# Edge stage of a four-layer graph network: compare rows and messages in PSUM, transposes through two banks, edges counted by TensorE

**Profile.** How to read it: one execution, slowest core, us unless ns; L and a number is a source line. 1 busy time by engine, 2 the same in 40 slices (tenths; PEclk the granted TensorE clock), 3 DMA queues, 4 the chain that set the end, 5 groups by cost and what they waited for, 6 DMA issues and landing times.

```text
span 4377.0 us, 80939 instructions
## 1 busy us (share of the span) xinstructions
PE 2661.3 (61%) x31311; PEld 2160.5 (49%) x31311; DVE 3094.8 (71%) x5877; ACT 1779.5 (41%) x3279; POOL 1973.2 (45%) x2034
## 2 busy tenths in 40 slices
PE   3555555555555555555556789666666666647693
PEld 2444444454454554444445445555565556534352
DVE  5888888888888887888876312677777777772405
ACT  1466556666566665666655000233333333320000
POOL 4777777777777777777771000111111111100000
PEclk9788888888788888888877899767667677668896
DMA  6565565654656656566445266233332333315551
GB/s 166 172 216 198 177 227 189 225 205 176 225 193 223 207 175 227 186 225 210 143 162 194 117 251 263 84 119 121 121 117 105 117 121 121 120 72 231 210 218 61
DMA packets 224920, 753.81 MB, mean 172 GB/s; under 512 B 68653, under 2 KB 82797, under 8 KB 218264
## 3 DMA queue, kind: packets, MB, share of 16 engines
q1 hardware_dynamic: 171736, 690.67, 43.0%
q0 software_dynamic: 52800, 57.90, 4.4%
HBM read 433.12 MB, written 315.25 MB: 171 GB/s over the span
## 4 chain that ended last, share of the span: by engine, by line
POOL 38%; PE 23%; DVE 19%; issue 14%; ACT 2%; DMA 1%; SPq 1%; POOLq 0%; ACTq 0%; DVEq 0%
POOL cells L2120 38%; PE ps L1394 12%; PE ps L1728 6%; DVE HK L1893 4%; DVE MB L1898 2%; ACT HK L1761 2%; PE ps L1710 1%; DVE SC L1847 1%; DVE SC L1851 1%; SPq L1981 1%; DVE QE L1883 1%; PE ps L1407 1%; PE ps L1286 1%; DMA RB<-cells 1%; DVE LQ L1885 1%
## 5 line engine op out<-in xcount | busy, mean ns | idle before, releaser
L2120 POOL DMA_INDIRECT cells<-rows,idx x1628 | 1764.8, 1084 | 551.7 <-issue 495.0
L2172 PE MATMUL ps<-hot,r_hot 128*128 128x256 fp8e4 x2450 | 445.7, 312 | 965.0 <-DVE hot L2399 938.8
L2275 ACT ACTIVATE TA<-ps 128x1024 fp8e4<-128x1024 f32 (+1 forms) x637 | 634.0, 995 | 847.6 <-PE ps L2172 825.2
L2172 PEld LDWEIGHTS ps<-hot,r_hot 128*128 128x128 fp8e4 x2450 | 212.5, 106 | 1110.4 <-DVE hot L2399 1076.5
L1812 POOL TENSOR_TENSOR step<-ext 50x129 f32<-50x129 f32 x49 | 20.6, 421 | 1338.3 <-ACT ext L1780 1338.3
L2398 DVE TENSOR_TENSOR r_hot<-iota_p,RB 128x512 fp8e4<-128x512 f32 (+1 forms) x637 | 423.0, 664 | 233.8 <-DMA RB<-cells 230.4
L1394 PE MATMUL ps<-AR,T 128*128 128x512 fp8e4 (+1 forms) x2744 | 532.5, 356 | 34.8 <-DVEq L1252 34.8
L2399 DVE TENSOR_TENSOR hot<-iota_p,RB 128x512 fp8e4<-128x512 f32 (+1 forms) x637 | 421.8, 662 | 0.0
L1394 PEld LDWEIGHTS ps<-AR,T 128*128 128x128 f16 x2744 | 270.8, 99 | 287.7 <-DVEq L1252 36.0
L1728 PE MATMUL ps<-MB,dh 128*128 128x136 f16 x2450 | 254.8, 296 | 188.1 <-DVE ZD L1902 188.1
L1680 PE MATMUL ps<-KN,rt 128*128 128x68 f16 x4900 | 247.5, 223 | 188.6 <-DMA rt<-r_turned 129.8
(11 more groups left out here) (268 smaller groups left out, 4548.3 us busy)
## 6 DMA issues: line engine op xcount, KB each, us to landing
AR<-adj SPq DMA_DIRECT2D x196, 800.0 KB, 9.8
cells<-empty SPq DMA_DIRECT2D x49, 1750.0 KB
RB<-cells SPq DMA_DIRECT2D x49, 1750.0 KB, 7.7
xe<-edge_attr SPq DMA_DIRECT2D x73, 704.0 KB
d_hots<-hot SPq DMA_DIRECT2D x49, 800.0 KB
r_turned<-TA SPq DMA_DIRECT2D x49, 800.0 KB
adj<-TA SPq DMA_DIRECT2D x49, 800.0 KB
d_turned<-TD SPq DMA_DIRECT2D x49, 800.0 KB
```

The lines of the kernel that those rows point to most:

```text
L2120: g.indirect_dma_start(out=cells, out_offset=bass.IndirectOffsetOnAxis(ap=idx[c % 4][0:m, u:u + 1], axis=0), in_=rows[c % 4][0:m, u, :], i ...
L2172: last = pe.matmul(ps_ta[:, k, :, :], r_hot[g % 3][:, k, :], ident_and(i % 2, t), start=True, stop=t < NB)
L2275: act.activation(TA[:, i % 2, :, t0 * P:(t0 + n) * P].rearrange("p k (t n) -> p t k n", n=P), ps_ta[:, 0:n, :, :], ACT.Copy, scale=ONE8, s ...
```

**Starting point.**

| | before |
|---|---|
| time, median of 3 (lowest to highest) | 4378.67 us (4364.08 to 4378.83) |
| the profiled execution, its own time | 4378.83 us |
| its span | 4377.0 us |
| granted TensorE clock, mean | 0.801 |
| busy, share of the span: PE / DVE / ACT / POOL | 61% / 71% / 41% / 45% |
| chain that ended last: POOL / PE / DVE / issue | 38% / 23% / 19% / 14% |

**Computes.**

```python
features = H[id_Xe[0]]                                   # gather by src
M_in = jnp.concatenate([features, Xe], axis=1)
Y = jax.nn.relu(M_in @ M_W.T + M_b)
Z = jax.ops.segment_sum(Y, id_Xe[1], num_segments=H.shape[0])   # scatter by dst
U_in = jnp.concatenate([H, Z], axis=1)
H_next = jax.nn.relu(U_in @ U_W.T + U_b)
```

**Change tried.** The row that the one-hots are compared with (`iota_p`, and `iota_q` from the third chunk on) is copied into PSUM and read there. The turned tiles of a unit no longer go through one bank pair and one bank for the destinations, each evicted once, but through two alternating banks in up to three fills (two tiles, two tiles, destinations), each evicted by itself. Edges per source block are counted by TensorE, by 22 matmuls with the triangle and 22 with a column of ones, and not by a reduction on VectorE; the running count is one row that VectorE copies. The mixed messages stay in PSUM, in place of the gathered ones, and mixing, relu and split are done for two units in one instruction. Scatter comes one step later.

```diff
-        q_cntf = sb("q_cntf", [P, NB])
-        q_cnt = sb("q_cnt", [P, NB], F16)
-        q_sum = [sb(f"q_sum{n}", [P, NB], F16) for n in range(2)]
+        taken = [sb(f"taken{n}", [P, NB]) for n in range(2)]
...
-        mt = [sb(f"mt{n}", [P, UNIT, D]) for n in range(3)]
-        Y = [sb(f"Y{n}", [P, UNIT, 2 * D + 1], F16) for n in range(3)]
+        Y = [sb(f"Y{n}", [P, 2 * UNIT, 2 * D + 1], F16) for n in range(3)]
...
-        ps_ta = ps[:, 3:5, :].rearrange("p b (t k n) -> p (b t) k n", k=2, n=P)
-        ps_gat = [ps[:, 5 + n, 0:UNIT * D].rearrange("p (t f) -> p t f", f=D) for n in range(2)]
+        ps_fill = [ps[:, 3 + n, :] for n in range(2)]
+        ps_gat = [ps[:, 5 + n, :].rearrange("p (t f) -> p t f", f=D) for n in range(2)]
         ps_z = ps[:, 7, 0:2 * D + 1]
         ps_x = ps[:, 1, 408:408 + NB]
-        ps_dt = ps[:, 2, :]
+
+        ps_taken = ps[0:1, 1, 408 + NB:408 + 2 * NB]
+        ps_iota_p, ps_iota_q = ps[:, 2, 0:P], ps[:, 2, P:P + NB]
...
-        STEPS = NU + 4
+        STEPS = NU + 5
+        PAIRED = -(-UNITS // 2)
...
+        FILL = {}
+        for g_ in range(NU):
+            for kind in (0, 1, 2):
+                if kind != 1 or unit(g_)[3] > 2:
+                    FILL[g_, kind] = len(FILL)
+
+        def turned_at(g):
+            return FILL[g, 1 if unit(g)[3] > 2 else 0] + 1
...
-                    sp.wait_ge(S("mixed"), UNITS * (i - 1))
+                    sp.wait_ge(S("mixed"), PAIRED * (i - 1))
...
-                pe.matmul(ps_x, tri16[:, :], q_cnt[:, :], start=True, stop=False)
-                pe.matmul(ps_x, ones16[:, :], q_sum[c % 2][:, :], start=False, stop=True).then_inc(S("before"), 1)
+                for dst, w in ((ps_x, tri16), (ps_taken, ones16)):
+                    for u in range(U):
+                        last = pe.matmul(dst, w[:, :], q_hot[:, u, :], start=u == 0, stop=c == 0 and u == U - 1)
+                    if c > 0:
+                        last = pe.matmul(dst, ones[0:1, 0:w.shape[1]], taken[c % 2][0:1, :], start=False, stop=True)
+                last.then_inc(S("before"), 1)
...
-            def turn_and_count(g):
+            def fill(g, kind):
                 i, u, t0, n = unit(g)
+                if (g, kind) not in FILL:
+                    return
+                f = FILL[g, kind]
                 pe.wait_ge(S("hots"), g + 1)
-                if g >= 1:
-                    pe.wait_ge(S("ta_kept"), g)
-                for k in range(n):
-                    t = t0 + k
-                    last = pe.matmul(ps_ta[:, k, :, :], r_hot[g % 3][:, k, :], ident_and(i % 2, t), start=True, stop=t < NB)
-                    if t == NB:
-                        last = pe.matmul(ps_ta[:, k, 1, :], ident8, ident8, start=False, stop=True)
-                last.then_inc(S("ta"), 1)
-
-            def turn_dst(g):
-                i, u, t0, n = unit(g)
-                pe.wait_ge(S("hots"), g + 1)
-                if g >= 1:
-                    pe.wait_ge(S("dt_kept"), g)
-                for k in range(n):
-                    last = pe.matmul(ps_dt[:, k * P:(k + 1) * P], d_hot[i % 2][:, t0 + k, :], ident8, start=True, stop=True)
-                last.then_inc(S("dt"), 1)
+                if f >= 2:
+                    pe.wait_ge(S("fill_kept"), f - 1)
+                if kind == 2:
+                    for k in range(n):
+                        last = pe.matmul(ps_fill[f % 2][:, k * P:(k + 1) * P], d_hot[i % 2][:, t0 + k, :], ident8, start=True, stop=True)
+                else:
+                    for k in fill_tiles(g, kind):
+                        t, at = t0 + k, 2 * P * (k % 2)
+                        last = pe.matmul(ps_fill[f % 2][:, at:at + 2 * P].rearrange("p (k n) -> p k n", k=2), r_hot[g % 3][:, k, :], ident_and(i % 2, t),
+                                         start=True, stop=t < NB)
+                        if t == NB:
+                            last = pe.matmul(ps_fill[f % 2][:, at + P:at + 2 * P], ident8, ident8, start=False, stop=True)
+                last.then_inc(S("filled"), 1)
...
-                pe.wait_ge(S("ta_kept"), g + 1)
-                if g >= 2:
-                    pe.wait_ge(S("mixed"), g - 1)
+                m = pair(g)[0]
+                pe.wait_ge(S("fill_kept"), turned_at(g))
+                if m >= 2:
+                    pe.wait_ge(S("split"), m - 1)
...
-                    turn_and_count(s)
+                    fill(s, 0)
+                    fill(s, 1)
                 if 0 <= s - 1 < NU:
                     gather(s - 1)
                 if s < NU:
-                    turn_dst(s)
-                if 0 <= s - 4 < NU:
-                    scatter(s - 4)
+                    fill(s, 2)
+                if 0 <= s - 5 < NU:
+                    scatter(s - 5)
...
-            def keep_ta(g):
+            def keep_fill(g, kind):
                 i, u, t0, n = unit(g)
-                act.wait_ge(S("ta"), g + 1)
-                if u == 0 and i >= 2:
+                if (g, kind) not in FILL:
+                    return
+                f = FILL[g, kind]
+                act.wait_ge(S("filled"), f + 1)
+                if u == 0 and kind == 0 and i >= 2:
                     act.wait_ge(S(f"stored{i % 2}"), 80 * (i // 2))
                     act.wait_ge(S("gathered"), UNITS * (i - 1))
-                act.activation(TA[:, i % 2, :, t0 * P:(t0 + n) * P].rearrange("p k (t n) -> p t k n", n=P), ps_ta[:, 0:n, :, :],
-                               ACT.Copy, scale=ONE8, saturate=False).then_inc(S("ta_kept"), 1)
-
-            def keep_dt(g):
-                i, u, t0, n = unit(g)
-                act.wait_ge(S("dt"), g + 1)
-                act.copy(TD[:, i % 2, t0 * P:(t0 + n) * P], ps_dt[:, 0:n * P], saturate=False).then_inc(S("dt_kept"), 1)
+                if kind == 2:
+                    act.copy(TD[:, i % 2, t0 * P:(t0 + n) * P], ps_fill[f % 2][:, 0:n * P], saturate=False).then_inc(S("fill_kept"), 1)
+                else:
+                    t1, m = t0 + 2 * kind, len(fill_tiles(g, kind))
+                    act.activation(TA[:, i % 2, :, t1 * P:(t1 + m) * P].rearrange("p k (t n) -> p t k n", n=P),
+                                   ps_fill[f % 2][:, 0:2 * P * m].rearrange("p (t k n) -> p t k n", k=2, n=P),
+                                   ACT.Copy, scale=ONE8, saturate=False).then_inc(S("fill_kept"), 1)
...
-            def relu_high(g):
-                i, u, t0, n = unit(g)
-                act.wait_ge(S("mixed"), g + 1)
-                if g >= 3:
-                    act.wait_ge(S("summed"), g - 2)
-                act.activation(Y[g % 3][:, 0:n, 0:D], mt[g % 3][:, 0:n, :], ACT.Relu).then_inc(S("high"), 1)
+            def relu_high(m):
+                i, t0, n = pair_tiles(m)
+                act.wait_ge(S("mixed"), m + 1)
+                if m >= 3:
+                    act.wait_ge(S("summed"), pair_end(m - 3))
+                act.activation(Y[m % 3][:, 0:n, 0:D], ps_gat[m % 2][:, 0:n, :], ACT.Relu).then_inc(S("high"), 1)
...
-                    do(TT(q_hot[:, :, :], qh[:, at].unsqueeze(2).to_broadcast([P, U, NB]), iota_q[:, :].unsqueeze(1).to_broadcast([P, U, NB]), ALU.is_equal))
-                    if c > 0:
-                        dve.wait_ge(S("before"), c)
-                    do(dve.tensor_reduce(q_cntf[:, :], q_hot[:, :, :].rearrange("p u q -> p q u"), AX, ALU.add))
-                    CP(q_cnt[:, :], q_cntf[:, :])
-                    TT(q_sum[(c + 1) % 2][:, :], q_sum[c % 2][:, :], q_cntf[:, :], ALU.add).then_inc(S("counted"), 1)
+                    iq = iota_q[:, :] if c < 2 else ps_iota_q
+                    TT(q_hot[:, :, :], qh[:, at].unsqueeze(2).to_broadcast([P, U, NB]), iq.unsqueeze(1).to_broadcast([P, U, NB]),
+                       ALU.is_equal).then_inc(S("counted"), 1)
...
+                    if c + 1 < CHUNKS:
+                        do(CP(taken[(c + 1) % 2][0:1, :], ps_taken))
...
-                    dve.wait_ge(S("ta"), g - 2)
-                at = iota_p[:, :].unsqueeze(1).to_broadcast([P, n, P])
+                    dve.wait_ge(S("filled"), turned_at(g - 3))
+                at = ps_iota_p.unsqueeze(1).to_broadcast([P, n, P])
...
-            def mix(g):
-                i, u, t0, n = unit(g)
-                dve.wait_ge(S("gathered"), g + 1)
-                if g >= 3:
-                    dve.wait_ge(S("split"), g - 2)
-                STT(mt[g % 3][:, 0:n, :], RB[i % 2][:, t0:t0 + n, 0:D], scale_s[:, 0:1], ps_gat[g % 2][:, 0:n, :], ALU.mult, ALU.add).then_inc(S("mixed"), 1)
-
-            def low(g):
-                i, u, t0, n = unit(g)
-                dve.wait_ge(S("high"), g + 1)
-                STT(Y[g % 3][:, 0:n, D:2 * D], mt[g % 3][:, 0:n, :], 0.0, Y[g % 3][:, 0:n, 0:D], ALU.max, ALU.subtract).then_inc(S("split"), 1)
+            def mix(m):
+                i, t0, n = pair_tiles(m)
+                dve.wait_ge(S("gathered"), pair_end(m))
+                v = ps_gat[m % 2][:, 0:n, :]
```

(54 more changed lines are left out.)

**Effect.** The edit saved 4.2% of the run time.

The changed kernel takes 4191.13 us, the kernel before 4373.35 us beside it: ratio 0.9582, 95% interval 0.9558 to 0.9606, some 182 us less.

What follows compares the result with a forecast made beforehand. The prediction took GpSimd's 1,628 indirect DMAs to bound the stage where the change acts. Its terms (tail 0, call durations 20 us, cleared-row waits 0 to 10 us) were summed as 4,379 less about 16: 4,362 us, range 4,270 to 4,386.

Steps and rivals of the forecast that it cites:

- GpSimd sets the pace, and VectorE's savings lie off the path: Where the change acts: GpSimd's 1,628 indirect DMAs, about 2,260 us, set the pace; VectorE follows with slack, nearly all savings off-path.
- The calls' excess over their median, about 197 us, is where a gain could be: GpSimd's indirect DMAs: median 962 ns, mean 0.121 us higher, times 1,628 calls, 197 us of excess on the path.
- A tenth of that excess, 20 us, is due to VectorE's instructions with two inputs in SBUF: GpSimd's call durations: PSUM operands give back what VectorE's two-operand SBUF reads cause, estimated at a tenth, 20 us.
- The tail costs nothing: Last rows' landing to next stage, 32 us: fewer calls save about 2 us, the longer pipeline takes it back: 0.
- The waits for cleared rows shrink by 0 to 10 us: GpSimd's waits for rows cleared from the SyncE queue: one may shrink, counted as 0 to 10 us.
- two more waits of 16 us each make the kernel slower: Coarser mixing holds the SyncE queue, GpSimd waits twice more, 4,410 us; chance of slower by over 0.5%: 0.09.
- The sum: Whole kernel: 4,379 us less about 16 us, predicted 4,362 us.

**Why the prediction was wrong.**

The main cause: in the kernel before, VectorE's compares took both inputs from SBUF, and an indirect DMA that GpSimd started while one ran was held, as a rule until 0.83 us past the compare's end; a call that began in the compare's last 0.2 us lost little or nothing. In the changed kernel the mean of the 1,628 calls fell from 1,084 to 967 ns, 190.5 us in sum, on the engine that sets the pace of the edge stage; the kernel became 182 us faster. To free a PSUM bank for the compared rows, the turned tiles go through two banks in three smaller fills. The kernel before with this and the rows moved to PSUM, and nothing else, took 4201.49 us, 173 us less than before; with the smaller fills alone and the rows in SBUF it took 4333.86 us, 33 us less.

- *GpSimd sets the pace, and VectorE's savings lie off the path.* Right in the main. The kernel before with only the smaller fills and the rows in PSUM kept VectorE busy 370 of 400 us, with 45% of the chain that ended last along VectorE, and still was only 10 us from the changed one. With the rows in SBUF, giving the count back to VectorE cost 11 us by the medians, 19 us against the runs beside it, with overlapping intervals. The count's reduction was 180 us of VectorE (74 of 2,429 ns), not some 170.
- *The calls' excess over their median, about 197 us, is where a gain could be.* Right: almost all of it came back.
- *A tenth of that excess, 20 us, is due to VectorE's instructions with two inputs in SBUF.* This step failed. The term measured 190.5 us for the whole change, nearly the whole excess; 121.0 us of it came back when nothing but the place of the compared rows differed (1715.0 to 1594.0 us). The reason given, that calls of 0.96 us stand beside the same compares, doesn't bear the conclusion: it matters whether the compare is already running when the call starts. A call that started 0.03 us after a compare took 1.48 us, while one that starts just ahead of a compare is done in 0.96 us. The test would have been to sort the calls by what VectorE runs at their start: in 600 us of the kernel before, the 255 of 430 calls that start under an instruction with two SBUF inputs carry 55.9 us of excess, and the other 175 carry 0.3 us. The trace of the kernel before shows it without any run.
- *The tail costs nothing.* Off by a little: from the last rows' landing to the next stage passed 36.2 us and not 32.0 us.
- *The waits for cleared rows shrink by 0 to 10 us; or two more waits of 16 us each make the kernel slower.* Neither: 31.9 us before, 34.8 us after. The two waits before were not 16 us each: 31.6 us stood ahead of the very first call and 0.3 us at the other, so there was nothing to shrink in the steady stretch. After, the first is 32.4 us and eight more are 0.3 us each.
- *The sum.* The terms, 0, 20 and 0 to 10 us, add up to 20 to 30 us less; the 16 us that were forecast do not follow from them. Beside 190.5 us this matters little.

The Trainium skill has the rule, in "SBUF — State Buffer", section "Who interferes with whom": a VectorE instruction with two SBUF inputs contends with a GpSimd instruction that reads SBUF, and the port pair that the two share is an exclusive lock, where issue order decides who blocks. The trace agrees for calls that start behind a compare: of 124 held calls in 600 us, 118 end 0.82 to 0.85 us after the compare under which they began. It shows nothing of the other direction: from 400 to 2200 us of the kernel before, compares of 128x512 took 0.68 us on average whether they began while a call ran (767) or between calls (173). The same section of the Trainium skill says that a VectorE instruction with at most one SBUF input, outside the two-port modes, doesn't contend; the trace agrees, at 0.95 us for a call under a reduction and 0.96 us under the compares that read PSUM. The Trainium skill adds there that an earlier probe saw no stall of a DMA by `tensor_tensor`. Here `tensor_tensor` did hold GpSimd's indirect DMAs, and the measurement decides. That the calls are held because they read their indices from SBUF fits this, but no run here moved the indices, so it is argued and not shown.

What stays open is why the smaller fills (33 us), and mixing and splitting two units in one instruction with the messages in PSUM (43 us), shorten the holds under compares that they don't change. The traces show that the calls meet the same compares at other points of them: in 600 us the chunk's compare held 19 of 20 calls before, and 2 of 20 with the smaller fills alone. What fixes that meeting was not tried. It hardly matters once the rows stand in PSUM: what the changed kernel has beyond them and the smaller fills is then worth 10 us (4201.49 to 4191.13 us).

**What to carry to other kernels.**

Where GpSimd sets the pace, look at the spread between the median and the mean of its calls, and sort the long ones by what VectorE was running when they started; a constant time from the end of one kind of VectorE instruction to the end of the call gives the hold away. One operand moved to PSUM takes the hold off, at no cost to the compare itself in this case. Savings on an engine that keeps up anyway were worth 10 us here, even with that engine 93% busy; but while the holds stood, rearranging its work moved the points at which calls met the compares, and that was worth tens of us.

**What the runs showed of the hardware that was not expected.**

A compare of 128x512 with one input in PSUM takes 685 ns, as with both in SBUF. Holds don't add: with the one-hots' row in SBUF the indirect DMAs averaged 1,028 ns, with the chunk's row there as well 1,029 ns. One hold can nearly double a call: a call of 0.96 us took 1.89 us under a compare of 1.27 us. And the hold goes one way here: no compare was seen to run longer for a call that began before it (0.68 us either way).
